# Reordering a fused delta-rule attention and mixture-of-experts kernel: Gram order, key buffer, shared MLP, returns

### What is the reference?

```python
xn = layernorm(x)                              # x: [4, 1024, 128], f32
# attention: 16 heads of 8
static = xn @ W.T
k = q = rmsnorm(xn.reshape(B, L, 16, 8)) * k_norm_w
v = -static;  beta = -(tanh(eta) * (1 - lam) / 8);  lam = sigmoid(lam_logit)
for t in range(L):                             # state S per batch row and head
    S = S * lam
    S = S + beta * outer(k_t, v_t - k_t @ S)
    o_t = q_t @ S
attn = layernorm(static + o) * o_norm_w + o_norm_b
# 8 experts, 2 of them for each token, and a shared MLP; mlp = square(relu(x @ fc.T)) @ proj.T
ffn = sum_e combine[:, e] * mlp(xn, fc[e], proj[e]) + mlp(xn, shared_fc, shared_proj)
out = x + attn + ffn
```

### What was edited?

Units 0 to 19 are shared tiles, then come the 71 slots, then the last 12 shared tiles. 14 units rather than 11 run ahead of the loop. The pass may start at beat 22 rather than 31. The shared sums stay in PSUM, without the identity matmul that added xs there, and VectorE adds four tiles at a time to xs; GpSimd adds the bias in the loop. The gram of the next step stands in the middle of the next beat. Half of the keys get a buffer of their own, `kn0`. The router's work comes before the constants, the first two key products before the slots' names, and the keys' rescaling in beat 3. Returns are spread over the last beats (`FINISH`). TensorE begins with 20 matmuls on ones.

```diff
 MASKS = 8
 CONSTS = 1 + 1 + 1 + 3 + 4 + 1 + 1 + 1 + TB + 1
 
-FIRST = 11
-
-PASS_FROM = 42
+FIRST, SHARED = 14, 20
+
+PASS_FROM = 22
+WARM = 20
 
 ROOM = 2600
-        if h < 2 * NT and n >= PASS_FROM and j >= ready.get(h // (2 * NT // QT), j + 1):
+        if h < 2 * NT and j >= PASS_FROM and j >= ready.get(h // HQ, j + 1):
             half, h = h, h + 1
         out.append((n if n < UNITS else None, half, lo, firsts[1] if len(firsts) > 1 else m, m))
 NF = NT // 4
-SLOTS_END = next(j for j, (n, _, _, _, _) in enumerate(PLAN) if n == UNITS - 1)
+
+GRAMS = [[] for _ in range(len(PLAN) + 1)]
+for j_, (_, _, lo_, _, hi_) in enumerate(PLAN):
+    GRAMS[j_ + 1] += [p // 2 + 1 for p in range(lo_, hi_) if p % 2 == 0 and p // 2 + 1 < QT * ST]
+SLOTS_END = SHARED + SLOTS - FIRST
+
+FINISH = {j: n for n, j in enumerate(range(SLOTS_END + 6, len(PLAN))) if n < NF - 1}
+
+
+def slot_of(n):
+
+    return n - SHARED if n is not None and SHARED <= n < SHARED + SLOTS else None
+
+
+def tile_of(n):
+
+    if n is None or SHARED <= n < SHARED + SLOTS:
+        return None
+    return n if n < SHARED else n - SLOTS
 
 
...
-        ks_of = [xnT, kn]
+        ks_of = [kn0, kn]
-        psS = bank(3)
+        psS = [bank(3 + g % 2) for g in range(SHARED // 4)] + [bank(0), bank(1), bank(4)]
...
 
-
-            pool.wait_ge(onb_in, 16)
-            for n in range(NG):
-                pool.wait_ge(xn_made, n + 1)
-                pool.wait_ge(xna_made, n + 1)
-                tl = slice(n * GT, (n + 1) * GT)
-                g.tensor_tensor(xs[:, tl, :], xs[:, tl, :], onb_sb[:, :].unsqueeze(1).to_broadcast([P, GT, D]),
+            def shift(n):
+
+                if n == 0:
+                    pool.wait_ge(onb_in, 16)
+                    pool.wait_ge(xn_made, NG)
+                    pool.wait_ge(xna_made, NG)
+                if n < SHARED // 4:
+                    pool.wait_ge(xs_shared, n + 1)
+                tl = slice(4 * n, 4 * n + 4)
+                g.tensor_tensor(xs[:, tl, :], xs[:, tl, :], onb_sb[:, :].unsqueeze(1).to_broadcast([P, 4, D]),
                                 ALU.add).then_inc(xs_made, 1)
 
...
+                    shift(j - 10)
                 if t is not None and t:
                     if t - 1 + XG < SLOTS:
                         fetch(t - 1 + XG)
                     send(t - 1)
-            send(SLOTS - 1)
+                if t == SLOTS - 1:
+                    send(t)
 
         @block.scalar
         def _(act):
...
 
-            for n, h, _, _, _ in PLAN:
+            for j, (n, h, _, _, _) in enumerate(PLAN):
                 t = slot_of(n)
-                if n == NT - 1:
+                if n == SHARED - 1:
                     for k in range(2):
                         act.wait_ge(xT_ps, k + 1)
                         to_T(k)
                 if n is not None and n + 1 < UNITS:
                     relu(n + 1)
-                if h == 0:
-                    stage(0)
+                if h is not None and h % HQ == 0:
+
+                    stage(h // 2)
                 if h is not None:
                     u_out(h)
                 if n is not None and n + 1 < UNITS:
                     if t >= NY:
                         act.wait_ge(y_out[t % NY], t // NY * 16)
                     a.activation(ys[t % NY], psY, ACT.Copy, scale=slot_w[:, t:t + 1]).then_inc(ys_made, 1)
-                elif n is not None:
-                    if n % 4 == 3:
-                        shared_out(n // 4)
-                    if 0 <= n - FIRST - 1 < NT // FACT:
-                        key_squares(n - FIRST - 1)
-                if t in (1, 3, 5, 7):
-                    key_halves(t // 2)
-                if h is not None and h % 2 == 0 and h + 2 < 2 * NT:
+                if j < NT // FACT:
+                    key_squares(j)
+                if t in (3, 6, 9, 12):
+                    key_halves(t // 3 - 1)
+                if h is not None and h % 2 == 0 and (h + 2) % HQ:
                     stage(h // 2 + 1)
                 if h is not None and h % 2 and h > 1:
                     deviation(h // 2 - 1)
...
+            def key_sums(n):
+                dve.wait_ge(sq_made, n + 1)
+                w = GT * H
+                v.tensor_reduce(ks[:, 1, n * w:(n + 1) * w],
+                                squares_of[:, n * w * HD:(n + 1) * w * HD].rearrange("p (i k) -> p i k", k=HD),
+                                AX.X, ALU.add).then_inc(ksum_made, 1)
+
+            for n in range(NG - 1):
+                key_sums(n)
...
+            def shared_in_xs(g):
+
+                dve.wait_ge(sy_ps, 4 * g + 4)
+                if g >= SHARED // 4:
+                    dve.wait_ge(xs_made, g + 1)
+                    dve.wait_ge(xs_done, 4 * g + 4 if g < NF - 1 else 4 * g)
+                v.tensor_tensor(flat(xs[:, 4 * g:4 * g + 4, :]), flat(xs[:, 4 * g:4 * g + 4, :]), psS[g], ALU.add).then_inc(xs_shared, 1)
+
+            shared_in_xs(0)
...
+            key_products(0)
+            key_products(1)
...
+            def update_keys():
+
+                dve.wait_ge(keywT_made, 1)
+                v.tensor_copy(keyw[:, :], pskw).then_inc(keyw_made, 1)
+                dve.wait_ge(keyw_made, 1)
+                dve.wait_ge(kT_ps, NT // 4)
+                v.tensor_tensor(kn[:, :, :], kn[:, :, :], keyw[:, :].unsqueeze(1).to_broadcast([P, NT, D]),
+                                ALU.mult).then_inc(kw_made, 1)
...
                                 ALU.add).then_inc(out_made, 1)
 
             for j, (n, h, lo, mid, hi) in enumerate(PLAN):
                 if h is not None and h % 2 == 0 and h:
                     norm_a(h // 2 - 1)
+                i = tile_of(n - 1 if n is not None else UNITS - 1 if j == UNITS - FIRST else None)
+                if i is not None and i % 4 == 3:
+                    shared_in_xs(i // 4)
                 solve(lo, mid)
                 if h is not None and h:
                     if h % 2 == 0:
                     elif h > 1:
                         norm_f(h // 2 - 1)
                 solve(mid, hi)
+                if j in FINISH:
+                    finish(FINISH[j])
+                if j == 3:
+                    update_keys()
                 if j == NT // FACT + 3:
                     dve.wait_ge(fac_ps, NT // FACT)
                     v.tensor_scalar(flat(fac[:, :, :]), psfac, 1.0, None, ALU.add).then_inc(fac_read, 1)
             for piece in norm_a, norm_b, norm_c, norm_d, norm_e, norm_f:
                 piece(NT - 1)
-            for n in range(NF):
+            if len(PLAN) == UNITS - FIRST:
+                shared_in_xs(NF - 1)
+            for n in range(len(FINISH), NF):
                 finish(n)
 
         @block.tensor
         def _(pe):
             mm, tr = nc.tensor.matmul, nc.tensor.transpose
 
+
+            pe.wait_ge(masks_made, 1)
+            for _ in range(WARM):
+                mm(pswarm, ones[:, :], ones[:, :], start=True, stop=True)
+
             pe.wait_ge(masks_made, MASKS)
 
...
 
-            def shared_down(i):
+            def shared_down(n):
+                i = tile_of(n)
+                g = i // 4
                 if i % 4 == 0 and i:
-                    pe.wait_ge(xs_shared, i // 4)
-                if i % GT == 0:
-                    pe.wait_ge(xs_made, i // GT + 1)
-                to = psS[:, i % 4 * D:(i % 4 + 1) * D]
-                mm(to, ident[:, :], xs[:, i, :], start=True, stop=False)
-                pe.wait_ge(h_made, i + 1)
+
+                    if g == 1:
+                        pe.wait_ge(max_made, 1)
+                    elif g < SHARED // 4:
+                        pe.wait_ge(xs_shared, g - 1)
+                    elif g < NF - 1:
+                        pe.wait_ge(gram_used, chunk_at[-1])
+                    else:
+                        pe.wait_ge(ys_made, SLOTS)
+                to = psS[g][:, i % 4 * D:(i % 4 + 1) * D]
+                pe.wait_ge(h_made, n + 1)
                 for f in range(FC):
-                    ins = mm(to, hs[i % 2][:, f * P:f * P + P], spj_sb[:, f, :], start=False, stop=(f == FC - 1))
+                    ins = mm(to, hs[n % 2][:, f * P:f * P + P], spj_sb[:, f, :], start=(f == 0), stop=(f == FC - 1))
                 ins.then_inc(sy_ps, 1)
 
             def slot_down(t):
-                pe.wait_ge(h_made, NT + t + 1)
+                pe.wait_ge(h_made, SHARED + t + 1)
 
                 pe.wait_ge(xT_made, min(t + 2, SLOTS))
...
-            pe.wait_ge(const_made, CONSTS)
-            tr(pskw, keywT[:, :], ident[:, :]).then_inc(keywT_made, 1)
+            for i in range(7, 10):
+                shared(i)
 
             def keys(g):
                 if g == 0:
...
             gram(0)
             for j, (n, h, lo, mid, hi) in enumerate(PLAN):
                 t = slot_of(n)
-                if n == NT - 1:
-
+                if n == SHARED - 1:
+
+                    pe.wait_ge(xs_shared, 4)
                     for k in range(2):
                         if k:
```

(172 more changed lines are left out.)

### What does the profiler show before the change?

One profiled execution on the slowest core, in us unless ns is written; L12 is line 12 of the kernel. 1 busy time (PEld: TensorE's weight loads), 2 busy tenths in 40 slices (PEclk: granted clock), 3 DMA queues, 4 the chain that ended last, 5 costly groups with the idle time before them and its releaser, 6 DMA issues.

```text
span 508.6 us, 11381 instructions
## 1 busy us (share of the span) xinstructions
PE 420.9 (83%) x3900; PEld 339.7 (67%) x3900; DVE 369.0 (73%) x760; ACT 307.3 (60%) x781; POOL 174.0 (34%) x172
## 2 busy tenths in 40 slices
PE   0499929948867999899999999899999999999730
PEld 0499718936766887777777777767777767677510
DVE  2955978978336798977889998998899853333456
ACT  2565824413443454886767767767778778878730
POOL 3330000034000000765545455555455446453300
PEclk9999977987899899999999999999999999999955
DMA  7420010041000001443333333323333333333089
GB/s 180 126 84 1 2 62 0 1 166 31 1 0 1 0 2 31 117 132 113 100 87 96 95 84 105 95 73 99 95 92 102 111 96 100 119 96 90 17 230 273
DMA packets 37751, 41.98 MB, mean 83 GB/s; under 512 B 5088, under 2 KB 25952, under 8 KB 37568
## 3 DMA queue, kind: packets, MB, share of 16 engines
q1 hardware_dynamic: 28608, 29.84, 20.0%
q0 software_dynamic: 4608, 9.32, 6.2%
q10 hardware_dynamic: 4480, 2.10, 1.5%
HBM read 32.38 MB, written 8.85 MB: 81 GB/s over the span
## 4 chain that ended last, share of the span: by engine, by line
PE 53%; ACT 20%; DVE 14%; issue 9%; DMA 2%; ACTq 0%; DVEq 0%
PE ps L1052 15%; PE ps L1142 9%; ACT xn L611 6%; PE ps L1077 5%; PE ps L1064 4%; ACT sh L523 4%; DVE R L932 4%; PE ps L1122 3%; PE ps L1172 3%; PE ps L1017 2%; ACT sh L517 2%; ACT slot_sb L575 2%; DVE tmp L913 2%; DMA xs<-x 2%; PE ps L1181 2%
## 5 line engine op out<-in xcount | busy, mean ns | idle before, releaser
L517 ACT ACTIVATE sh<-ps 128x512 f32<-128x512 f32 x103 | 61.6, 598 | 127.0 <-PE ps L1052 127.0
L445 POOL DMA_INDIRECT slot_sb<-table,row_of x71 | 84.1, 1185 | 128.6 <-DVE row_of L863 76.1
L451 POOL DMA_INDIRECT slot_y<-slot_sb,dest_of x71 | 74.1, 1044 | 118.6 <-ACT slot_sb L653 114.8
L902 DVE TENSOR_TENSOR tmp<-ps,GY 128x1024 f32<-128x1024 f32 (+3 forms) x88 | 75.1, 879 | 32.4 <-PE ps L1142 31.4
L1052 PE MATMUL ps<-slot_sb,wst 128*128 128x128 f32 x568 | 78.7, 282 | 9.1 <-ACT slot_sb L575 7.6
L1052 PEld LDWEIGHTS ps<-slot_sb,wst 128*128 128x128 f32 x568 | 69.9, 191 | 21.3 <-ACT slot_sb L575 18.9
L1077 PE MATMUL ps<-pj_sb,sh 128*128 x568 | 75.6, 276 | 0.0
L1142 PE MATMUL ps<-xn,headsum 128*128 128x512 f32 (+7 forms) x176 | 67.5, 495 | 7.7 <-issue 7.6
L611 ACT COPY xn<-ps 32x128 f32<-32x128 f32 x256 | 65.0, 254 | 12.2 <-PE ps L1172 9.7
L1077 PEld LDWEIGHTS ps<-pj_sb,sh 128*128 128x128 f32 x568 | 71.7, 197 | 0.4 <-issue 0.4
L913 DVE SCALAR_TENSOR_TENSOR tmp<-tmp,powr 128x1792 f32<-128x1792 f32 (+13 forms) x56 | 67.9, 1213 | 0.1
(11 more groups left out here) (169 smaller groups left out, 588.0 us busy)
## 6 DMA issues: line engine op xcount, KB each, us to landing
wst<-fcT SPq DMA_DIRECT2D x71, 256.0 KB
table<-xn SPq DMA_DIRECT2D x4, 512.0 KB, 3.2
pj_sb<-pjT SPq DMA_DIRECT2D x1, 2048.0 KB, 7.8
KT<-slot_y SPq DMA_DIRECT2D x8, 256.0 KB, 4.9
tmp<-slot_y SPq DMA_DIRECT2D x8, 256.0 KB, 5.1
slot_sb<-table,row_of POOLq DMA_INDIRECT x71, 3.3
slot_y<-slot_sb,dest_of POOLq DMA_INDIRECT x71, 2.3
xs<-x SPq DMA_DIRECT2D x8, 128.0 KB, 6.3
```

Of the source, the lines that this page charges most:

```text
L445: g.indirect_dma_start(out=xg[t % XG], out_offset=None, in_=table, in_offset=bass.IndirectOffsetOnAxis(ap=row_of[:, t:t + 1], axis=0)).the ...
L451: g.indirect_dma_start(out=slot_y, out_offset=bass.IndirectOffsetOnAxis(ap=dest_of[:, t:t + 1], axis=0), in_=ys[t % NY], in_offset=None).t ...
L517: a.activation(hr[n % 2], psH[n % 2], ACT.Relu).then_inc(h_relu, 1)
L902: v.tensor_tensor(to, gram.to_broadcast([P, m, 2, QB]), GY[:, s:s + 1, :, cols].to_broadcast([P, m, 2, QB]), ALU.mult).then_inc(gram_used, 1)
```

### How long did it take before?

| what | value |
|---|---|
| median of 3 runs | 511.95 us |
| profiled execution, its span | 510.54 us, 508.6 us |
| busy: TensorE, VectorE, ScalarE, GpSimd | 420.9, 369.0, 307.3, 174.0 us |
| slots' up products (L1052, x568) and down products (L1077, x568) | 78.7 and 75.6 us |
| shared up products (L1052, x256) and down products (L1064, x256) | 38.2 and 36.2 us |
| grams (L1142, x176) | 67.5 us |
| u_out copies (L611, x256) | 65.0 us |
| mean granted TensorE clock | 0.947 |

### Did it help?

The kernel now needs 3.8% less time.

The changed kernel takes 491.47 us on the median of 4 runs (490.34 to 495.12) against 511.62 us, a ratio of 0.9615 with a 95% interval of 0.9555 to 0.9675: 20 us gained where 31 were forecast, and inside the range of 468 to 498 us. The profiled execution took 495.12 us, the longest of the four, so its stretches run a few microseconds long: the two profiled spans differ by 15.4 us, the medians by 20.2.

A forecast was written before the change was run, and what follows sets the result against it. The prediction took TensorE to bound the loop of beats, and subtracted savings in head, loop and tail from the old time: 512 - 6 - 16 - 9 = 481 us, range 468 to 498.

The forecast's parts named there:

- The loop: Loop of beats from 115 us on: fewer identity matmuls, three shared units moved ahead, 90 beats for 95; 16 us saved.
- terms of 7, 7 and 3 us: Loop savings: three shared units moved ahead 7 us, identity matmuls removed 7 us, waits given back by fewer beats about 3 us.
- The way to a slower kernel: Mid-beat gram: VectorE could wait on it before masking, 0.7 us over some 60 beats, 42 us, about 523 us; slower 0.04.
- The head: Before the loop: first key products precede names and key rescaling, partly paid back by constants and first shared sums; 6 us saved.
- The tail: After the loop: seven of eight returns and most stores go into the last beats; about 9 us saved.
- The matmuls on ones: TensorE's warm-up matmuls at the start: priced at nothing, or a microsecond.

### Why was the prediction right in direction and 10 us too low?

The main cause of the measured outcome: the head became 16.6 us and the tail 4.5 us shorter, and the loop gave back what its five saved beats were worth because the grams (TensorE's products of keys for the solver) were moved ahead of the down product. With the grams alone put back to the end of the beat the kernel took 471.9 us rather than 491.5, and its loop 356.3 us rather than 379.5. So the change is worth some 39 us without that part, and that part costs some 20. That the time fell inside the range is partly luck: the head gave 10.6 us that nobody had forecast, about half of what the loop missed.

- **The loop was forecast 16 us shorter: wrong, and this is the step that failed.** The prediction took TensorE for the bound, counted its removed work (three shared units, the identity matmuls, five beats; its terms of 7, 7 and 3 us add up to 17, not 16) and named the grams' new place only as the way to a slower kernel. The counts held: the plan has 90 beats, and with the grams put back the loop is 17.5 us shorter than before. What failed is the premise that the order of TensorE's own work is free. A beat is a loop between engines: TensorE reads the state, ScalarE copies the rows, TensorE updates the state, VectorE masks it. The gram belongs to no link of that loop; at the beat's end it kept TensorE busy while VectorE masked and ScalarE copied the next slot's rows. Ahead of the down product it delays both, and nothing fills the end. In the beats that hold solver and pass together, TensorE's time without a matmul is 22.4 us in the changed kernel and 12.2 us with the grams put back; 7.2 of the 10.2 us are its wait for the masked state (10.0 against 2.8 us). As the Trainium skill says in "PSUM — Partial Sum Buffer", Engine vs sequencer instructions, matmuls start and complete in program order. The trace agrees: in one beat of the changed kernel the gram starts at 382.56 us and the down product, which ScalarE waits for, at 383.85. So a filler that comes early goes ahead of what others wait for.
- **The way to a slower kernel was seen, but through the wrong wait.** The prediction let VectorE wait for a gram of its own beat, 0.7 us over 60 beats. That wait is there, 19.1 us in all in the beats that hold solver and pass together; yet with each beat's grams chosen as in the kernel before, but still in the middle of the beat, it is gone and the kernel took 493.5 us, no less. (There TensorE waits 7.3 us for VectorE instead, so that wait's own price is not shown.) With the same grams behind the down product but ahead of the update it took 480.9 us, and behind the update 471.9. So a gram ahead of the down product costs 12.6 us, and one ahead of the update 9.0 more.
- **The head was forecast 6 us shorter and gave 16.6: right in kind, the term mis-sized.** The prediction counted only the first products' move ahead of names and rescaling, less the constants; that is about 5.4 us in the trace (11.2 us from VectorE's last marking of the slots to the first gram before, 5.8 after). It missed 4.9 us up to the router's scores, 3.8 of them because x's second group is worked on at 7.6 us rather than 11.4 (small transfers that were issued beside x now come behind it; that it is they was not tried). And it missed 4.7 us up to that last marking, mostly the keys' sum of squares: 4.42 us in one piece before, 1.22 us now, the rest of it in an earlier wait. The last 1.6 us lie between the first gram and the first beat.
- **The tail was forecast 9 us shorter and gave 4.5: the term mis-sized.** Seven of eight returns did move into the last beats. But only SyncE's half of the stores moved with them; ScalarE's stand behind its loop in its program. In the changed kernel's timeline:

```profile
483.63 7.77 ACTq L346 DMA_DIRECT2D out<-xs  x16
...
485.13 0.69 DVE L1020 TENSOR_TENSOR xs<-xs,tmp 128x512 f32<-128x512 f32 x1
```

  VectorE ends at 485.8 us, but the last of ScalarE's 16 stores is issued by 491.4, 0.49 us apiece, and the span ends at 493.1. In "DMA: Bandwidth & Descriptors", Issuing engines are not separate DMA queues, the Trainium skill says that the time to initiate a transfer is usually small beside the transfer. The trace agrees for one store, 0.49 us against 1.8 us from issue to landing for 64 KB; but 16 issues in a row set the end.
- **The matmuls on ones were priced at nothing, or a microsecond: right.** Without them the kernel took 492.1 us. The Trainium skill has the throttled clock as TensorE's default, released by activity ("TensorE: Matmul & The Clock Gate", Part 1). The trace agrees: the first matmuls on ones take 0.43 us each, the last 0.28. But TensorE then waits 3.78 us for its first work, and only four transposes run at the faster pace before it is lost.
- **A smaller loss, of the shared units' split around the slots.** The first slots now come in beat 6, while GpSimd still waits for the key norms before it fetches more rows:

```profile
141.10 0.53 POOL L483 MEMSET xn<- 128x512 f32 x1 [29.98 <-PE ps L1216]
```

```profile
PE ps L1092 <- DMA slot_sb<-table,row_of: 4.5, 1, 4.5
```

  TensorE waits 4.5 us once for a slot's rows (2.3 us with the grams put back). No run took this wait away.

### What carries over to other kernels?

Where the grams stood was worth 20 us of 491 here. When an engine is busy 96% of a loop that several engines close together, ask of each of its instructions whether another engine waits for it, and put those first; work that nobody waits for at once belongs behind the last instruction that somebody does wait for. A count of the bounding engine's work holds only as long as that order does. When work is moved off the end, follow each engine's program: what stands behind its loop there stays at the end.

### What was not expected of the hardware?

The mean granted clock of two kernels can't be compared when their first record of the clock falls differently. The first record lies 5.3 us into the trace with the matmuls on ones and 40.6 us without them, and what comes ahead of it is shown at 1.00. So without the ones the mean is 0.975 and the stretch from 12 to 40 us is shown at 1.00, with them 0.935 and 0.51; yet four transposes take 1.09 us in both, and the kernels' times agree. The 0.947 of the kernel before reads high in the same way: its stretch from 12 to 42 us is shown at 1.00, and four transposes take 1.09 us there too. What matmuls of one shape take tells the level there, not the column.
